# A recurrent scan step rewritten on four engines, with two matmuls added whose result nothing reads

**Trace summary.** One profiled execution on the slowest core, in us unless ns is written; L12 is line 12 of the kernel. 1 busy time (PEld: TensorE's weight loads), 2 busy tenths in 40 slices (PEclk: granted clock), 3 DMA queues, 4 the chain that ended last, 5 costly groups with the idle time before them and its releaser, 6 DMA issues.

```text
span 1310.1 us, 25223 instructions
## 1 busy us (share of the span) xinstructions
PE 1187.4 (91%) x7419; PEld 793.8 (61%) x7419; DVE 815.3 (62%) x3916; ACT 331.3 (25%) x679; POOL 441.8 (34%) x755
## 2 busy tenths in 40 slices
PE   4869999999999999999999999998999999899993
PEld 2336666666666666666666666675666666655552
DVE  5496777677776777777677677754666555542224
ACT  1161212122121221212212122102444444431221
POOL 0004445544455444544445544420111111120112
PEclk9885656556665566566566556579999999979997
DMA  3027000000000000000000000005000000510112
GB/s 125 1 105 292 0 0 0 0 0 0 0 0 0 0 0 0 0 0 0 0 0 0 0 0 0 0 1 210 19 19 18 18 18 0 208 62 17 36 44 73
DMA packets 12392, 41.41 MB, mean 32 GB/s; under 512 B 3073, under 2 KB 6897, under 8 KB 10545
## 3 DMA queue, kind: packets, MB, share of 16 engines
q1 hardware_dynamic: 10256, 35.61, 7.5%
q0 software_dynamic: 2112, 5.51, 1.3%
HBM read 37.38 MB, written 5.56 MB: 33 GB/s over the span
## 4 chain that ended last, share of the span: by engine, by line
PE 70%; DVE 17%; ACT 6%; issue 5%; DMA 2%; POOL 0%; POOLq 0%; DVEq 0%; SPq 0%; ACTq 0%
PE bank L494 14%; PE bank L591 7%; PE bank L530 5%; PE bank L516 5%; PE bank L541 3%; ACT m_b L1292 3%; PE bank L575 3%; PE bank L549 3%; PE bank L484 3%; PE bank L489 3%; PE bank L599 3%; PE bank L762 2%; PE bank L537 2%; PE bank L729 2%; PE bank L787 2%
## 5 line engine op out<-in xcount | busy, mean ns | idle before, releaser
L494 PE MATMUL bank<-m_b,p_bd 128*128 128x128 f32 x904 | 297.4, 457 | 0.5 <-ACT m_b L1292 0.5
L494 PEld LDWEIGHTS bank<-m_b,p_bd 128*128 128x128 f32 x904 | 219.1, 316 | 47.7 <-issue 46.7
L1440 POOL TENSOR_TENSOR outer<-m_g,arena 128x512 f32<-128x512 f32 x112 | 141.1, 1260 | 274.3 <-DVE m_g L947 274.3
L1286 ACT ACTIVATE cols<-cols 128x1 f32<-128x1 f32 x112 | 22.7, 203 | 514.1 <-DVE cols L969 514.1
L541 PE MATMUL bank<-ident,m_g 128*128 128x128 f32 x448 | 144.1, 419 | 0.0
L1447 POOL TENSOR_TENSOR m_g<-m_g,outer 128x384 f32<-128x384 f32 x112 | 123.7, 1104 | 8.8
L1059 DVE TENSOR_REDUCE arena<-bank 112x1 f32<-112x375 f32 x128 | 70.0, 547 | 79.3 <-PE bank L591 78.5
L591 PE MATMUL bank<-tables,arena 128*112 128x375 f32 x256 | 104.6, 492 | 9.3 <-ACT arena L1318 7.1
L541 PEld LDWEIGHTS bank<-ident,m_g 128*128 128x128 f32 x448 | 101.1, 241 | 13.1 <-POOL m_g L1447 9.9
L1466 POOL TENSOR_TENSOR arena<-tables,small 128x448 f32<-128x448 f32 x32 | 29.8, 933 | 219.1 <-PE bank L591 177.2
L1292 ACT COPY m_b<-bank 128x512 f32<-128x512 f32 x112 | 65.6, 586 | 94.1 <-PE bank L541 94.1
(11 more groups left out here) (235 smaller groups left out, 2139.3 us busy)
## 6 DMA issues: line engine op xcount, KB each, us to landing
tables<-in_w_r SPq DMA_DIRECT2D x8, 1536.0 KB, 11.3
arena<-ks_dram SPq DMA_DIRECT2D x4, 1792.0 KB, 11.4
arena<-in_ctx_t SPq DMA_DIRECT2D x8, 375.0 KB, 3.1
rows_dram<-in_c_zero SPq DMA_DIRECT2D x1, 1792.0 KB, 16.5
arena<-rows_dram POOLq DMA_DIRECT2D x14, 128.0 KB, 2.3
out_dram<-w_out POOLq DMA_DIRECT2D x14, 128.0 KB, 2.0
arena<-in_w_shared SPq DMA_DIRECT2D x1, 1536.0 KB, 7.6
mask_i<-in_mask SPq DMA_DIRECT2D x8, 187.5 KB, 3.8
```

What stands on the lines that cost most here:

```text
L494: last = mm(st_bank[:, c * P:(c + 1) * P], flat_p, m_b[:, c, :], start=False, stop=False, skip_group_check=True)
L1440: nc.gpsimd.tensor_tensor(outer[:, :, :].rearrange("p c (n b) -> p c n b", b=B), spread(g_a, 2, N), spread(ks_all[:, bass.ds(t, 1), :].rea ...
```

**Timings so far.**

- time, median of 3 runs: 1311.77 us (1311.57 to 1313.27)
- span of the profiled execution, first to last instruction: 1310.1 us
- error matmul (line 516), first and last start: 90.9 and 857.1 us
- PE, PEld busy: 1187.4 (91%), 793.8 (61%)
- DVE, ACT, POOL busy: 815.3 (62%), 331.3 (25%), 441.8 (34%)
- mean granted TensorE clock, whole span: 0.733
- chain that ended last, by engine: PE 70%, DVE 17%, ACT 6%, issue 5%, DMA 2%

**Reference program.**

```python
def _newton_schulz(G):                     # a, b, c = 3.4445, -4.775, 2.0315; one round
    X = G.T / (jnp.linalg.norm(G) + 1e-07)
    A = X @ X.T
    Bm = b * A + c * (A @ A)
    X = a * X + Bm @ X
    return X.T

def step(carry, inp):
    S, m = carry
    xi, ki, qi, di = inp
    eps = di / (1.0 + di * jnp.sum(ki * ki, axis=-1, keepdims=True))
    err = jnp.einsum('bdn,bn->bd', S, ki) - xi
    grad = (eps * err)[..., None] * ki[:, None, :]
    m = BETA * m + grad
    S = S - ALPHA * jax.vmap(_newton_schulz)(m)
    y = jnp.einsum('bdn,bn->bd', S, qi)
    return ((S, m), y)
```

**Patch.** The scan step is rewritten. The matmuls `minus_x` and `to_inner` go. The base and error matmuls take 32 channels of each chunk at a time, so that a VectorE transpose in 32 x 32 blocks (`turn_e`) puts channels on the partitions; GpSimd prepares `eps` and `eps * x` ahead (`rates`), and two VectorE operations make `g_a`. `y` is saved by ScalarE, and gated by GpSimd in groups of 4 steps. The matrix `p_bd` for the update of `S` is made a step later on VectorE (`polynomial`, behind `g_a`), and the four chunks of `s_update` stand in two pairs. The Gram-square matmul takes 8 columns more, from which `w_bd` is made with scalars that are prepared beside it. Between the error matmuls and the mg matmuls TensorE gets two 128 x 128 float32 matmuls of `ident` with `block_ones` into a PSUM bank that nothing reads.

```diff
@@ -469,25 +473,16 @@
                     project(ec, hf)
 
 
-            e_bank, a_bank, mg_bank, sp_bank = bank[0], bank[1], bank[2], bank[4]
+            e_bank, mg_bank, sp_bank = bank[0], bank[2], bank[4]
             g2_bank, st_bank, mt_bank = bank[5], bank[6], bank[7]
             flat_p = p_bd[:, :, :].rearrange("p n b -> p (n b)")
 
             def base_terms(kq_t):
 
-                for c in range(C):
-                    last = mm(e_bank[32 * c:32 * c + kq_t.shape[1], 0:P], kq_t, s_b[:, c, :], start=True, stop=False,
-                              skip_group_check=True)
+                for a in range(C):
+                    last = mm(e_bank[32 * a:32 * a + kq_t.shape[1], 0:P], kq_t, s_b[:, :, 32 * a:32 * a + 32],
+                              start=True, stop=False, skip_group_check=True)
                 last.then_inc(base_ready, 1)
-
-            def minus_x(t):
-                mm(a_bank[:, 0:C * B], neg_ident[:, :], x_a[:, bass.ds(t, 1)].rearrange("p o c b -> p (o c b)"),
-                   start=True, stop=False, skip_group_check=True)
-
-            def to_inner():
-
-                mm(a_bank[:, 0:2 * C * B], e_c[:, :], pick[:, :], start=False, stop=True,
-                   skip_group_check=True).then_inc(a_ready, 1)
 
             def s_update(cs):
@@ -512,18 +508,12 @@
 
                     pe.wait_ge(mb_ready, LEAD + t)
                     pe.wait_ge(wbd_ready, LEAD + t)
-                    for c in range(C):
-                        last = mm(e_bank[32 * c:32 * c + B, 0:P], w_bd[:, :], m_b[:, c, :], start=False, stop=True,
-                                  skip_group_check=True)
+                    for a in range(C):
+                        last = mm(e_bank[32 * a:32 * a + B, 0:P], w_bd[:, :], m_b[:, :, 32 * a:32 * a + 32], start=False,
+                                  stop=True, skip_group_check=True)
                     last.then_inc(err_ready, 1)
-                    pe.wait_ge(y_saved, LEAD + t)
-                    minus_x(t)
-                    pe.wait_ge(e_copied, t + 1)
-                    to_inner()
-
-                    pe.wait_ge(pbd_ready, LEAD + t)
-                    pe.wait_ge(sb_ready, LEAD + t)
-                    s_update((0,))
+                    for k in range(2):
+                        mm(bank[1][:, k * P:(k + 1) * P], ident[:, :], block_ones[:, :], start=True, stop=True)
 
                     pe.wait_ge(g_ready, t + 1)
                     for c in range(C):
@@ -531,11 +521,14 @@
                                   m_g[:, c, :, :].rearrange("p n b -> p (n b)"), start=True, stop=True,
                                   skip_group_check=True)
                     last.then_inc(mg_ready, 1)
-                    s_update((1, 2))
+
+                    pe.wait_ge(pbd_ready, LEAD + t + 1)
+                    pe.wait_ge(sb_ready, LEAD + t)
+                    s_update((0, 1))
 
                     pe.wait_ge(ur_ready, t + 1)
                     mm(sp_bank[:, 0:N + 1], spread_u[:, :], u_row[:, :], start=True, stop=True).then_inc(spread_ready, 1)
-                    s_update((3,)).then_inc(s_ready, 1)
+                    s_update((2, 3)).then_inc(s_ready, 1)
 
                     def turn_m(c):
                         return nc.tensor.transpose(mt_bank[:, c * P:(c + 1) * P], m_a[c], ident[:, :])
@@ -543,31 +536,26 @@
                     pe.wait_ge(ma0_ready, LEAD + t + 1)
                     turn_m(0)
                     pe.wait_ge(ma_ready, t + 1)
-                    for c in range(1, C - 1):
-                        turn_m(c)
+                    for c in range(1, C):
+                        last = turn_m(c)
+                    last.then_inc(mt_ready, 1)
+
                     pe.wait_ge(bd_ready, t + 1)
-                    mm(g2_bank[:, 0:N], gram_bd[:, :, :].rearrange("p n b -> p (n b)"), gram[:, :],
+                    pe.wait_ge(ybd_ready, t + 1)
+                    mm(g2_bank[:, 0:N + B], gram_bd[:, :, :].rearrange("p n b -> p (n b)"), gram_y[:, :],
                        start=True, stop=True).then_inc(gram2_ready, 1)
-                    turn_m(C - 1).then_inc(mt_ready, 1)
 
                     pe.wait_ge(sb_ready, LEAD + t + 1)
                     pe.wait_ge(now_ready, t + 1)
                     base_terms(now[par][:, F_KQ.start:F_KQ.start + 32])
 
             pe.wait_ge(mb_ready, LEAD + L)
-            pe.wait_ge(pbd_ready, LEAD + L)
+            pe.wait_ge(pbd_ready, LEAD + L + 1)
             pe.wait_ge(sb_ready, LEAD + L)
             s_update(range(C)).then_inc(s_ready, 1)
-            pe.wait_ge(y_saved, LEAD + L)
-            minus_x(L)
-            pe.wait_ge(e_copied, L + 1)
-            to_inner()
+            pe.wait_ge(et_ready, L + 1)
             pe.wait_ge(sb_ready, LEAD + L + 1)
             base_terms(kq[:, L + 1, :])
-            pe.wait_ge(y_saved, LEAD + L + 1)
-            minus_x(L + 1)
-            pe.wait_ge(e_copied, L + 2)
-            to_inner()
 
 
             def k_project(b, par, g, to):
...
-            e_bank, a_bank, mg_bank, sp_bank, g2_bank = bank[0], bank[1], bank[2], bank[4], bank[5]
-            a_view = a_bank[:, 0:2 * C * B].rearrange("p (e c b) -> p e c b", e=2, c=C)
...
+            e_bank, mg_bank, sp_bank, g2_bank = bank[0], bank[2], bank[4], bank[5]
+
+            def turn_e(par, t):
+                dve.wait_ge(y_saved, LEAD + t - 1)
+                v.transpose(e_t[par][:, :], e_bank[:, 0:P]).then_inc(et_ready, 1)
+
+            def invert(par, t):
+                v.reciprocal(eps[par][:, :], eps_a[:, bass.ds(t, 1)].rearrange("p o c b -> p (o c b)")).then_inc(recip_ready, 1)
+
+            def polynomial(t):
+
+                v.scalar_tensor_tensor(poly[:, :], g2_bank[:, 0:N], r2c, gram, ALU.mult, ALU.add).then_inc(poly_ready, 1)
+                dve.wait_ge(poly_ready, t + 1)
+                v.scalar_tensor_tensor(ns_p[:, :], poly[:, :], r2b, scaled_eye, ALU.mult, ALU.add).then_inc(p_ready, 1)
+                dve.wait_ge(p_ready, t + 1)
+                dve.wait_ge(s_ready, LEAD + t)
+                v.scalar_tensor_tensor(p_bd[:, :, :], spread(ns_p[:, :], 2, B), rneg, block_mask[:, :, :],
+                                       ALU.mult, ALU.mult).then_inc(pbd_ready, 1)
+
+            def step(par, t, last=False):
+                if not last:
+                    invert(1 - par, t + 1)
+                dve.wait_ge(err_ready, t + 1)
+                turn_e(par, t)
+                dve.wait_ge(et_ready, t + 1)
+                dve.wait_ge(eps_ready, t + 1)
+                dve.wait_ge(xe_ready, t + 1)
+                v.tensor_tensor(g_one[:, :, :], e_rows[par][:, :, 0:B], eps[par][:, :].rearrange("p (c b) -> p c b", b=B),
+                                ALU.mult).then_inc(g1_ready, 1)
+                dve.wait_ge(g1_ready, t + 1)
+                v.tensor_tensor(g_a, g_one[:, :, :], x_eps[par][:, :].rearrange("p (c b) -> p c b", b=B),
+                                ALU.subtract).then_inc(g_ready, 1)
+                polynomial(t)
+
+                dve.wait_ge(mg_ready, t + 1)
+                v.tensor_tensor(mg_m[:, :, :], mg_bank[:, 0:P + B].rearrange("p (n b) -> p n b", b=B),
+                                spread(tile_mask[:, :], 1, N + 1), ALU.mult).then_inc(mgm_ready, 1)
+                dve.wait_ge(mgm_ready, t + 1)
+                v.tensor_reduce(u_row[:, :], mg_m[:, :, :], AX.X, ALU.add).then_inc(ur_ready, 1)
+
+                dve.wait_ge(outer_ready, t + 1)
+                v.tensor_tensor(m_a[0], m_a[0], outer[:, 0, :], ALU.add).then_inc(ma0_ready, 1)
+
+                dve.wait_ge(spread_ready, t + 1)
+                dve.wait_ge(now_ready, t + 1)
+                v.tensor_tensor_reduce(junk2[:, :], sp_bank[:, 0:N + 1], now_all[par][:, 0:N + 1], 1.0, 0.0, ALU.mult,
+                                       ALU.add, v_col).then_inc(v_ready, 1)
+                v.scalar_tensor_tensor(gram1[:, :], sp_bank[:, 0:N], now[par][:, F_COL], gram, ALU.mult,
+                                       ALU.add).then_inc(gram1_ready, 1)
+                v.tensor_tensor_reduce(junk[:, :], sp_bank[:, 0:N + 1], now[par][:, F_TRACE], 1.0, trace,
+                                       ALU.mult, ALU.add, trace1).then_inc(trace1_ready, 1)
+                dve.wait_ge(v_ready, t + 1)
+                dve.wait_ge(gram1_ready, t + 1)
+                v.scalar_tensor_tensor(gram, now[par][:, F_ROW], v_col, gram1[:, :], ALU.mult,
+                                       ALU.add).then_inc(gram_ready, 1)
+                dve.wait_ge(trace1_ready, t + 1)
+                v.tensor_scalar(trace, trace1, 0.0, None, ALU.max).then_inc(trace_ready, 1)
+                dve.wait_ge(gram_ready, t + 1)
+                v.tensor_tensor_reduce(junk3[:, :], gram, now[par][:, F_NEXT], 1.0, 0.0, ALU.mult,
...
+                                       ALU.add, gk_col).then_inc(gk_ready, 1)
+                v.tensor_tensor(gram_bd[:, :, :], spread(gram, 2, B), block_mask[:, :, :], ALU.mult).then_inc(bd_ready, 1)
```

(211 more changed lines are left out.)

63 lines of the change are left out of this document (removed).

**Outcome.** Slower: a run takes 15.5% more time than it did.

The changed kernel takes 1516.73 us (median of 4 runs, 1512.3 to 1518.6) against 1311.71 us before: a ratio of 1.1553, 95% interval [1.1534, 1.1571]. The forecast was 1284 us.

A forecast was written before the change was run, and what follows sets the result against it. It took TensorE to bound most scan steps at its lower clock, and a ring of small VectorE operations at full clock: 7.15 - 0.37 x 1.35 = 6.65 us a step, 112 x 0.25 = 28 us less, so 1284 us, range 1225 to 1325.

The forecast's parts named there:

- stays near 7.15 us: Scan step at the lower clock: 1.11 us of removed matmuls is given back by 1.15 us of added ones.
- The second step of the prediction: Scan: two added full matmuls fill a TensorE stretch of short ones, so full clock rises from 18% to 35 to 40%.
- 35 to 40%: Share of scan time at TensorE's full clock expected after the change, instead of 18% before.
- 1.35 us a step: Scan step: gain of full over lower clock, multiplied by a full-clock share of 0.37.
- About 5.8 us: Changed scan step at full clock, with the added matmuls hidden behind VectorE work.
- an estimate of 5.9 us: Scan step of the kernel before, wholly at full clock: 7.11 - 0.21 / 0.18, with small VectorE operations binding.
- the added matmuls hide behind VectorE's work at the full clock: Scan step: at full clock the two added matmuls should hide behind the VectorE transpose and two operations after it.
- about 0.3 us of delay: Scan step at the lower clock: added matmuls outlast the VectorE transpose and two operations behind it by this much.

**Why the prediction was wrong.**

**The main cause, which the prediction did not have: VectorE operations that wait for GpSimd.** The rewritten scan step makes `ns_p` (128 x 16) and `p_bd` (128 x 128), two operations of `polynomial`, right behind the gradient, the moment at which GpSimd starts its outer product. Both read two tensors from SBUF, and each then lasts until the GpSimd operation beside it is over: 1.27 and 1.06 us instead of 0.24 and 0.35 us, 195 us over 112 steps of a loss of 205 us. With `poly` and `ns_p` in PSUM, and nothing else changed, they take 0.24 and 0.35 us beside the same GpSimd work, and the kernel takes 1315.57 us instead of 1516.73 us. With `outer` held back until `p_bd` is written they take the same 0.24 and 0.35 us, and the kernel 1388.4 us. The Trainium skill says this on the page "SBUF — State Buffer", section "Who interferes with whom": a VectorE instruction with two SBUF inputs contends with a GpSimd instruction that reads SBUF, the pair of ports that the two share is an exclusive lock, and the order of issue decides who blocks. The trace agrees: `ns_p` started 0.01 us behind `outer` and ended 0.03 us behind it.

**The step of the prediction that failed first** was that a step at the lower clock "stays near 7.15 us", because the matmuls that go (1.11 us) and those that come (1.15 us) cancel. It took the step as bound by TensorE and moved VectorE's polynomial without pricing it in its new place. In the changed kernel a step at clock 0.50 takes 8.70 us (503.86 to 512.56 us, for one), with a wait of TensorE for `p_bd` of 1.81 us in it; with `poly` and `ns_p` in PSUM it takes 6.97 us. The durations of `ns_p` and `p_bd` in the kernel before were those beside an idle GpSimd; its timeline showed 3.37 us of idle time ahead of `outer`, with `ns_p` and `p_bd` inside it.

**The second step of the prediction was that the added matmuls raise the clock, and that this pays.** In the changed kernel the clock did not move: 0.59 between 150 and 850 us before, 0.59 after, and 0.59 with the matmuls taken out again, which took 1515.33 us, the time of the change. Once the waits for GpSimd are gone (`poly` and `ns_p` in PSUM) the first part is right: 0.69 with the matmuls, which is 38% of the time at the full level where 35 to 40% was forecast, and 0.57 without. The second part is wrong: the kernel takes 1315.57 and 1314.86 us. The prediction valued the full clock at 1.35 us a step, 7.15 against 5.8 us. In the rewritten step with PSUM tiles it is worth about 0.54 us: steps wholly at the full level took 6.43 us on average (6.30 to 6.57 us), those at the lower level 6.97 us. On the chain TensorE has only the error matmuls (in some steps), one pair of `s_update` and the spreading matmul, and they are done within 3.9 us of a step of 6.95 us. Much of the full clock that the added matmuls brought fell into the part behind them: 29 steps with a clock of 0.7 to 0.8 still took 6.87 us, while without the matmuls 33 steps with such a clock, full in their first half, took 6.46 us.

**The term that was mis-sized.** "About 5.8 us" for a step at the full clock was carried over from an estimate of 5.9 us for the kernel before and not added up along the new ring; with PSUM tiles such a step measured 6.43 us. `poly`, `ns_p` and `p_bd` now stand on the ring ahead of `s_update` (0.17, 0.25 and 0.36 us of the chain in one such step, with 0.11 us between the last two), and in some steps `eps` and `x_eps` come on GpSimd behind `w_bd`, so that the gradient waits for them.

**What was right:** that the added matmuls hide behind VectorE's work at the full clock. They do so at the lower level too, where about 0.3 us of delay was expected: with PSUM tiles they push the mg matmuls from 1.50 to 1.69 us behind the error matmuls, but `p_bd`, for which the ring waits next, is written 2.35 us behind the error matmuls either way, and the step stays at 6.97 us. They cost nothing in the changed kernel either (1516.73 with and 1515.33 us without them, intervals that overlap).

**What stays open.** Freed of the waits, the scan step is 6.89 us, as long as before (6.90 us), yet the kernel is 0.3% slower (1.0029 [1.0017, 1.0042]). In the profiles the time from the last error matmul to the end is 460.9 us instead of 453.0 us, and 4.4 us of this lie in matmuls that the change does not touch: 16 transposes behind the cross-attention took 3.26 us at a granted clock of 0.50, where they took 1.77 us at 1.00 before, and the 32 matmuls that follow took 10.09 us at 0.71 instead of 7.17 us at 1.00. Why the clock is lower there is open, and so is why it did not rise in the scan of the changed kernel.

**What to carry to other kernels.**

When an operation is moved, look at what runs on the neighbouring engine in its new place, not only at whose result it waits for: a VectorE operation with two tensor inputs in SBUF that started just behind a long GpSimd operation lasted here until that one was over. Such a wait stands in the profile as busy time with a longer mean (1269 instead of 236 ns), not as idle time, so compare the mean duration of the same operation before and after. Placing one input in PSUM took the wait away without touching the order of the work (1516.73 to 1315.57 us).

Matmuls without use raised TensorE's clock here from 0.57 to 0.69 and gained nothing: look first at how much of the chain is TensorE's, and in which part of the step.

**What the runs showed of the hardware that was not expected.**

- The wait is for the whole GpSimd operation, however small VectorE's own work: a 128 x 16 operation of 0.24 us took 1.27 us on average beside a GpSimd operation of 1.26 us. An operation with one input in PSUM beside the same GpSimd operation took 0.24 us.
- Order decided who waited. VectorE's add to `m_g`, started 0.04 us ahead of GpSimd's add (506.82 and 506.86 us with `outer` held back), kept its 0.29 us, and GpSimd's took 1.10 instead of 0.99 us. Started 0.10 us behind (843.36 and 843.26 us with PSUM tiles), VectorE's took 1.04 us and GpSimd's 0.99 us.
- TensorE's records filled 95% of a stretch (663.82 of 700 us, the kernel before) at a mean clock of 0.59, and 84% (584.58 us) at 0.69 with full 128 x 128 matmuls added to the rewritten step: of these two stretches the busier had the lower clock.
